# A small vision transformer layer with expert routing on eight cores, rewritten at four stages: pixels, first norm, attention, experts

**Profiler page.** One profiled execution on the slowest core, in us unless ns is written; L12 is line 12 of the kernel. 1 busy time (PEld: TensorE's weight loads), 2 busy tenths in 40 slices (PEclk: granted clock), 3 DMA queues, 4 the chain that ended last, 5 costly groups with the idle time before them and its releaser, 6 DMA issues.

```text
span 129.0 us, 2169 instructions; the slowest of 8 cores (125.2 to 129.0 us)
## 1 busy us (share of the span) xinstructions
PE 95.7 (74%) x547; PEld 74.6 (58%) x547; DVE 66.5 (52%) x173; ACT 44.4 (34%) x116; POOL 42.0 (33%) x80
## 2 busy tenths in 40 slices
PE   5919930890049999659987689999999899999300
PEld 4516610660029978558855656579898757688100
DVE  0110300032977224967975865453578788656740
ACT  0009104200001476925344352345646452522200
POOL 7500004000567049970002414312003563344620
PEclk9995896579755559999999965899999999999955
DMA  2983129242989100000000000000000000000101
GB/s 47 232 249 114 77 80 241 87 133 75 287 249 326 71 0 3 3 0 0 5 0 0 0 3 5 0 0 0 0 5 0 3 3 0 20 9 0 35 0 35
DMA packets 2529, 7.72 MB, mean 60 GB/s; under 512 B 288, under 2 KB 1087, under 8 KB 2390
## 3 DMA queue, kind: packets, MB, share of 16 engines
q1 hardware_dynamic: 2518, 7.59, 20.0%
HBM read 7.29 MB, written 0.30 MB: 59 GB/s over the span
## 4 chain that ended last, share of the span: by engine, by line
PE 51%; DMA 17%; DVE 8%; issue 6%; SPq 6%; POOL 4%; ACT 3%; POOLq 1%; DVEq 0%; ACTq 0%
DMA xt<-in_xt 17%; PE ps L748 13%; PE ps L639 11%; PE ps L676 7%; PE ps L701 6%; SPq L224 3%; DVE kz L942 3%; PE ps L685 3%; PE ps L661 3%; PE ps L712 2%; PE ps L761 2%; PE ps L616 2%; SPq L221 1%; PE ps L735 1%; POOL side L327 1%
## 5 line engine op out<-in xcount | busy, mean ns | idle before, releaser
L607 PE MATMUL ps<-wp,xT 128*111 128x256 f32 (+1 forms) x36 | 12.0, 508 | 8.7 <-ACT xT L495 5.7
L607 PEld LDWEIGHTS ps<-wp,xT 128*111 128x111 f32 (+1 forms) x36 | 8.3, 238 | 12.7 <-issue 10.2
L879 DVE BATCH_NORM_STATS2 stat<-xt 111x6 f32<-111x384 f32 (+1 forms) x6 | 3.1, 551 | 22.1 <-DMA xt<-in_xt 22.1
L676 PE MATMUL ps<-kz,qz 64*111 64x148 f32 (+1 forms) x128 | 12.1, 322 | 3.0 <-DVE prob L970 3.0
L276 POOL TENSOR_SCALAR var_eps<-mv 111x1 f32<-111x1 f32 (+1 forms) x12 | 2.8, 229 | 28.7 <-DVE mv L1013 15.3
L294 POOL TENSOR_TENSOR we_lo<-we,we_hi 128x512 fp32r<-128x512 f32 x8 | 10.5, 1335 | 4.7 <-ACT we_hi L452 4.7
L676 PEld LDWEIGHTS ps<-kz,qz 64*111 64x111 f32 (+1 forms) x128 | 8.8, 176 | 5.3 <-issue 4.8
L942 DVE TENSOR_SCALAR kz<-kT,cst 128x148 f32<-128x148 f32 (+1 forms) x16 | 8.9, 618 | 4.2 <-ACT kT L396 4.2
L639 PE MATMUL ps<-hT,wa 128*128 128x74 f32 (+1 forms) x48 | 11.0, 401 | 0.0
L639 PEld LDWEIGHTS ps<-hT,wa 128*128 128x128 f32 x48 | 10.1, 270 | 1.0 <-issue 0.9
L701 PE MATMUL ps<-vbd,pT 111*111 111x153 f32 (+3 forms) x72 | 10.0, 274 | 0.8 <-issue 0.4
(11 more groups left out here) (96 smaller groups left out, 178.2 us busy)
## 6 DMA issues: line engine op xcount, KB each, us to landing
we<-in_we SPq DMA_DIRECT2D x1, 2048.0 KB
wp<-in_wp SPq DMA_DIRECT2D x1, 768.0 KB, 7.0
wa<-in_wa SPq DMA_DIRECT2D x1, 768.0 KB, 19.8
wb<-in_wb SPq DMA_DIRECT2D x1, 768.0 KB, 9.8
xT<-in_xT SPq DMA_DIRECT2D x2, 333.0 KB, 12.3
xt<-in_xt SPq DMA_DIRECT2D x2, 333.0 KB
rows<-in_rows SPq DMA_DIRECT2D x1, 444.0 KB
xT<-in_xT SPq DMA_DIRECT2D x1, 294.0 KB, 4.6
```

Of the source, the lines that this page charges most:

```text
L607: last = pe.matmul(bank(EMBED[t])[0:XW[t], 0:D], xT[t][:, f, :], wp[:, f, :], start=(f == 0), stop=(f == FC - 1))
L676: last = pe.matmul(bank(SCORES + r)[0:m, 0:KW], qz[GROUP * r:GROUP * (r + 1), c, q0:q0 + m], kz[GROUP * r:GROUP * (r + 1), c, IMAGE0[t] + ...
```

**Starting point.**

- median of 3 runs: 133.96 us
- the profiled execution: 130.56 us, span 129.0 us on its slowest core (125.2 to 129.0 on the eight)
- TensorE products / weight loads, busy: 95.7 us (74%) / 74.6 us (58%)
- VectorE, ScalarE, GpSimd, busy: 66.5, 44.4, 42.0 us
- chain that ended last: PE 51%, DMA 17%, DVE 8%, issue 6%, SP's queue 6%, POOL 4%, ACT 3%
- read from HBM: 7.29 MB

**Task.**

```python
# x: 64 images of 3 x 96 x 96; patches of 16 x 16 -> 36 patches + 1 class token = 37 rows of an image
patches = ...                                   # (64, 36, 768)
z = layernorm(patches) * g1 + b1                # first norm
z = layernorm(z @ W_proj + b_proj) * g2 + b2    # (64, 36, 256)
h = concat([cls, z]) + pos_emb                  # (64, 37, 256)
h = layernorm(h + attention(h) @ Wo.T + bo)     # 16 heads of 16, softmax over 37 keys
# feed-forward: a second attention, and 8 experts of which each row takes its best 2
gate = softmax(h @ W_gate + b_gate)             # (.., 8)
combine = gate, with all but the two largest set to 0
moe = sum_e combine[e] * (h @ W_experts[e] + b_experts[e])    # W_experts (8, 256, 256)
h = layernorm(h + attention2(h) + moe)
```

**Patch.**

- Pixels are loaded once, rows on partitions, and turned on TensorE (18 transposes); the copies out of PSUM apply the gain. Row-wise transfers are padded to 80, 112 and 112 rows, the output too. The constants go over ScalarE's queue.
- First norm: (-mean, deviation, deviation) of a row become three rows, and one product with (sums, offset sums, bias) adds the correction into the projection's own PSUM group.
- Attention goes by pairs of images (4 a layer), one image at partitions 0 to 36, the other at 64 to 100, all 16 heads in one softmax. Values are projected straight with keys on partitions, in pieces of 37 x 128. The outputs come out turned, in blocks of 32 partitions, with the softmax's sums by products with ones.
- Experts: the gate's weights are spread over the partitions by a product, VectorE multiplies the turned tokens of all 296 rows by them, ScalarE and GpSimd split the product in high and low part, and TensorE adds all 8 experts up in two PSUM banks. The sum is turned back before the last norm.

Each function with a `+` replaces its counterpart of before; the lines removed are left out but for a few.

```diff
@@ constants @@
+PADDED = tuple(-(-m // 16) * 16 for m in ROWS)
+MOST = max(PADDED)
+PAIRS = B // 2
+PT = 2 * S
+UPPER = 64
+BOTH = UPPER + S
+HP = HEADS // 2
+HC = HP // DC
+BATCHES = (((0, 1), (2,)), ((0, 1), (2,)))
+RING = 3
...
@@ block.sync @@
-            sp.dma_start(cst[:, :], a["cst"]).then_inc(in_cst, 16)
-            pixels_turned(0)
-            sp.dma_start(wp[:, :, :], a["wp"]).then_inc(in_wp, 16)
-            pixels_turned(1)
-            pixels(0)
...
+    def pixels(t):
+        m = PADDED[t]
+        sp.dma_start(xr[0:m, t, :], a["xr"][t, 0:m, :]).then_inc(in_x[t], 16)
+    pixels(0)
+    patch_weights(0)
+    patch_weights(1)
+    pixels(1)
+    pixels(2)
+    sp.dma_start(rows[:, :, :], a["rows"]).then_inc(in_rows, 16)
...
+    sp.dma_start(be[:, :], a["be"]).then_inc(in_be, 16)
+    sp.dma_start(we[:, :, :], a["we"]).then_inc(in_we, 16)
@@ block.gpsimd @@
+    def deviation(t):
+        m = ROWS[t]
+        pool.wait_ge(mean_made, t + 1)
+        pool.tensor_scalar(ve[0:m, t:t + 1], mvx[0:m, t, GAIN_ROW + 1:GAIN_ROW + 2], EPS, 1.0, ALU.add, ALU.mult
+                           ).then_inc(ve_made, 1)
+        pool.wait_ge(ve_made, t + 1)
+        pool.tensor_tensor(mvx[0:m, t, GAIN_ROW + 1:STATS_END], ve[0:m, t:t + 1].to_broadcast([m, 2]),
+                           half[0:m, 0:1].to_broadcast([m, 2]), ALU.pow).then_inc(dev_made, 1)
+    def weighted_lo(e):
+        r = e % RING
+        pool.wait_ge(xhi_made, e + 1)
+        if e >= RING:
+            pool.wait_ge(ex_ps, DC * (e - RING + 1))
+        pool.tensor_tensor(xw_lo[:, r, :, :], xw[:, r, :, :], xw_hi[:, r, :, :].bitcast(F32), ALU.subtract
+                           ).then_inc(xlo_made, 1)
+    def add_attended(p):
+        n0 = PT * p
+        pool.wait_ge(o_sb, pair_no(1, p) + 1)
+        pool.wait_ge(tT_sb, TILES + TILES_OF_PAIR[p][-1] + 1)
+        pool.tensor_tensor(bT[:, :, n0:n0 + PT], tT[1][:, :, n0:n0 + PT], aT[1][:, :, n0:n0 + PT], ALU.add
+                           ).then_inc(b_made, 1)
@@ block.scalar @@
+    def probs_out(L, p, h):
+        act.wait_ge(p_ps, half_no(L, p, h) + 1)
+        if L == 1:
+            act.wait_ge(o_ps, half_no(0, p, h) + 1)
+        src = bank(PROBS[L][p][h])[0:BOTH, :].rearrange("p (k i q) -> p k i q", k=HC, i=2)[:, :, :, 0:S]
+        act.activation(pT[:, p, HC * h:HC * (h + 1), :].rearrange("p k (i q) -> p k i q", i=2), src, ACT.Copy
+                       ).then_inc(p_sb, 1)
+    def round_weighted(e):
+        act.wait_ge(xw_made, e + 1)
+        if e >= RING:
+            act.wait_ge(ex_ps, DC * (e - RING + 1))
+        act.activation(xw_hi[:, e % RING, :, :], xw[:, e % RING, :, :], ACT.Copy).then_inc(xhi_made, 1)
...
+    experts_hi(0)
+    keys_out(0, 1)
+    experts_hi(1)
+    queries_out(0, 1)
+    exps(0, 0)
...
@@ block.tensor @@
+    def turn_pixels(t, k):
+        m = ROWS[t]
+        if k == 0:
+            pe.wait_ge(in_x[t], 16)
+        b = PIXELS[t][k]
+        take(b, *((pixd_sb, t + 1) if k == 0 else (pixa_sb, 2 * t + 2)))
+        for f in range(4 * k, (4, FC)[k]):
+            last = pe.transpose(bank(b)[:, (f - 4 * k) * m:(f - 4 * k + 1) * m], xr[0:m, t, f * P:(f + 1) * P], ident[0:m, 0:m])
+        last.then_inc(pix_ps, 1)
+    def shift(t):
+        m = ROWS[t]
+        pe.wait_ge(st_sb, t + 1)
+        if t == 0:
+            pe.wait_ge(sums_sb, 1)
+            pe.wait_ge(in_bp, 16)
+        pe.matmul(bank(EMBED[t])[0:m, 0:D], st3[GAIN_ROW:STATS_END, t, 0:m], sums[GAIN_ROW:STATS_END, :],
+                  start=False, stop=True, skip_group_check=True).then_inc(u_ps, 1)
+    def values(L, p):
+        b, w = VALUES[L][p], (wa, wb)[L]
+        pe.wait_ge(tT_sb, TILES * L + TILES_OF_PAIR[p][-1] + 1)
+        if p == 0:
+            pe.wait_ge((in_wa, in_wb)[L], 16)
+        take(b, v_sb, 2 * (pair_no(L, p) + 1))
+        for i in range(2):
+            n0 = S * (2 * p + i)
+            for c in range(DC):
+                for g in range(2):
+                    q0 = UPPER * g
+                    last = pe.matmul(bank(b)[q0:q0 + S, i * P:(i + 1) * P], tT[L][:, c, n0:n0 + S],
+                                     w[:, c, 2 * D + P * g:2 * D + P * (g + 1)], start=(c == 0), stop=(c == DC - 1))
+        last.then_inc(v_ps, 1)
+    def scores(L, p):
+        b = batch_of_pair(L, p)
+        pe.wait_ge(q_sb, DC * (batch_no(L, b) + 1))
+        pe.wait_ge(kz_sb, DC * (batch_no(L, b) + 1))
+        take(SCORES[0], sub_made, RG * pair_no(L, p) + 1)
+        take(SCORES[1], sub_made, RG * pair_no(L, p) + 2)
+        for c in range(DC):
+            for i in range(2):
+                n0 = S * (2 * p + i)
+                for r in range(RG):
+                    rows_of = slice(UPPER * r, UPPER * (r + 1))
+                    last = pe.matmul(bank(SCORES[r])[UPPER * i:UPPER * i + S, c * KW:(c + 1) * KW], qT[rows_of, c, n0:n0 + S],
+                                     kz[rows_of, c, 2 * p + i, :], start=True, stop=True)
+        last.then_inc(s_ps, 1)
+    def turn_probs(L, p, h):
+        pe.wait_ge(exp_made, pair_no(L, p) + 1)
+        if L == 0 and p == 0 and h == 0:
+            pe.wait_ge(probs_zero, 1)
+        b = PROBS[L][p][h]
+        take(b, p_sb, half_no(L, p, h) + 1)
+        for k in range(HC):
+            two = prob[:, p, 2 * (HC * h + k):2 * (HC * h + k) + 2, :].rearrange("p s w -> p (s w)")[:, 0:BOTH]
+            last = pe.transpose(bank(b)[0:BOTH, P * k:P * k + BOTH], two, ident[0:BOTH, 0:BOTH])
+        last.then_inc(p_ps, 1)
+    def attend(L, p, h):
+        pe.wait_ge(p_sb, half_no(L, p, h) + 1)
+        if h == 0:
+            pe.wait_ge(v_sb, 2 * (pair_no(L, p) + 1))
+            if L == 0 and p == 0:
+                pe.wait_ge(ob_made, 3)
+            take(OUT, o_sb, pair_no(L, p) + 1)
+        o = bank(OUT)
+        for i in range(2):
+            for k in range(HC):
+                pe.matmul(o[32 * k:32 * (k + 1), h * PT + i * S:h * PT + (i + 1) * S], vbd[:, 2 * p + i, HC * h + k, :],
+                          pT[:, p, HC * h + k, i * S:(i + 1) * S], start=True, stop=True)
+        for k in range(HC):
+            last = pe.matmul(o[32 * k:32 * (k + 1), (DC + h) * PT:(DC + h + 1) * PT], ob[:, :], pT[:, p, HC * h + k, :],
+                             start=True, stop=True)
+        last.then_inc(o_ps, 1)
+    def spread_weights(e):
+        pe.wait_ge(c_sb, TILES)
+        if e == 0:
+            pe.wait_ge(sel_made, 1)
+        take(SPREAD[e], xw_made, e + 1)
+        pe.matmul(bank(SPREAD[e])[:, 0:NTOK], selw[:, e, :], combS[0:LO_ROW + E, :], start=True, stop=True).then_inc(sp_ps, 1)
+    def experts(e):
+        pe.wait_ge(xlo_made, e + 1)
+        pe.wait_ge(welo_made, DC * (e // 2 + 1))
+        terms = [(w, x, i) for w, x in ((we_hi, xw_hi), (we_lo, xw_hi), (we_hi, xw_lo)) for i in range(DC)]
+        for c in range(DC):
+            for k, (w, x, i) in enumerate(terms):
+                last = pe.matmul(bank(SUM[c])[:, 0:NTOK], w[:, i, e * D + c * P:e * D + (c + 1) * P], x[:, e % RING, i, :],
+                                 start=False, stop=(e == E - 1 and k == len(terms) - 1))
+            last.then_inc(ex_ps, 1)
+    def turn_back(t):
+        m, n0 = ROWS[t], ROW0[t]
+        pe.wait_ge(y_sb, DC)
+        take(BACK[t], yn_made, t + 1)
+        for c in range(DC):
+            last = pe.transpose(bank(BACK[t])[0:m, c * P:(c + 1) * P], yT[:, c, n0:n0 + m], ident)
+        last.then_inc(y_ps, 1)
...
+    scores(1, 3)
+    experts(0)
+    turn_probs(1, 2, 0)
+    spread_weights(3)
+    attend(1, 1, 0)
...
+    attend(1, 3, 0)
+    experts(4)
+    spread_weights(7)
+    experts(5)
+    attend(1, 3, 1)
+    experts(6)
+    experts(7)
+    turn_back(0)
@@ block.vector @@
+    def gained(t):
+        m = ROWS[t]
+        dve.wait_ge(pix_ps, 2 * t + 1)
+        gain = cst[:, C_GO:C_GO + 8].rearrange("p (f g) -> p f g", g=2)[:, :, 0:1]
+        dve.tensor_tensor(xT[t][:, 0:4, 0:m], bank(PIXELS[t][0])[:, 0:4 * m].rearrange("p (f n) -> p f n", f=4),
+                          gain.to_broadcast([P, 4, m]), ALU.mult).then_inc(pixd_sb, 1)
+    def less_max(L, p):
+        u = pair_no(L, p)
+        dve.wait_ge(s_ps, u + 1)
+        if L == 1:
+            dve.wait_ge(p_ps, half_no(0, p, 1) + 1)
+            dve.wait_ge(sub_made, RG * (pair_no(0, p) + 1))
+        for r in range(RG):
+            s8 = bank(SCORES[r])[0:BOTH, 0:HP * S].rearrange("p (h k) -> p h k", k=S)
+            m8 = mx[:, p, HP * r:HP * (r + 1)]
+            dve.tensor_reduce(m8, s8, AX.X, ALU.max).then_inc(max_made, 1)
+            dve.wait_ge(max_made, RG * u + r + 1)
+            dve.tensor_tensor(prob[:, p, HP * r:HP * (r + 1), 0:S], s8, m8.unsqueeze(2).to_broadcast([BOTH, HP, S]), ALU.subtract
+                              ).then_inc(sub_made, 1)
+    def divide(L, p):
+        dve.wait_ge(o_ps, half_no(L, p, 1) + 1)
+        if L == 1:
+            dve.wait_ge(o_sb, pair_no(0, p) + 1)
+        o = bank(OUT)[:, 0:2 * DC * PT].rearrange("p (g c q) -> p g c q", g=2, c=DC)
```

(210 more changed lines are left out.)

1344 lines of the change are left out of this document (531 added, 813 removed).

**After the run.** The kernel now needs 9.9% less time.

The rewritten kernel takes 118.93 us (median of 10 runs, 118.38 to 119.81) beside 133.66 us before (10 runs, 131.12 to 141.37). The ratio is 0.9007, 95% interval 0.877 to 0.9244: faster by about a tenth, where 109 us was forecast. Medians here are of all executions, while the ratios leave out those in which one die ran longer than the other at a lower granted clock; so 0.9007 is not 118.93 divided by 133.66.

A forecast was written before the change was run, and what follows sets the result against it. The prediction took the front as bound by DMA and the rest by TensorE. It summed 134 - 17 - 3 + 5 - 8 = 111 us, with less idle between units taking it to 109, range 99 to 120.

The forecast's parts named there:

- the sign: Whole kernel: the change makes it faster, chance 0.93, against 0.03 within 2% and 0.04 slower.
- Front: Before attention: pixels loaded once in rows of a multiple of 16 start attention near 20 us, not 37; 17 us back.
- Experts: TensorE's expert products: 96 of 296 columns and ten spreads take about 15 us against 17.9, so 3 us less.
- GpSimd's split: Expert weights on GpSimd: 1.5 us for each expert, just under TensorE's 1.9 an expert.
- Values and outputs: Attention on TensorE: values become 64 short products, outputs 192 tiny ones where 36 stood; 5 us more together.
- VectorE's lighter load and a body without a slow start: Body: fewer masks, no picking on VectorE and no slow-clock start give back 8 us.
- 2 more from less idling: Between units: less idle time takes the forecast from 111 to 109 us.
- Tail of 9.5 us stays: End of kernel: the tail stays at 9.5 us, as the turning back replaces the adds.
- The rival: Tiny products at score-product price (30 us for outputs) and experts waiting for routing and split: 137 us; slower given 0.04.

**Why the forecast of 109 us had the sign right and the size too large.**

**The main cause of the measured gain is the row count of the pixel transfers.** Padding them from 74 and 111 rows to 80 and 112, alone, in the old kernel, takes it from 130.31 to 117.0 us on one chip, 13.3 us; the whole rewriting gained 14.7 us on its own chip (133.66 to 118.93). With 74 and 111 rows put back in the rewritten kernel it takes 127.29 us, 3 us less than the old kernel on the same chip.

**The main cause of the miss is a body that got longer.** The rewritten kernel was forecast at 109 us and took 118.93. The stage from the first tokens to the last expert product went from 81.9 to 88.6 us, where about 74 was forecast (81.9 - 3 + 5 - 8 - 2). Most of that is one idle hole of TensorE in the first attention and the low clock behind it: with the hole filled by four useless products the kernel takes 110.39 us instead of 117.41 on one chip.

The Trainium skill, "DMA: Bandwidth & Descriptors", section "Why a DMA increments its semaphore by 16 and not by 1", says that a transfer is spread over the largest number of engines up to 16 that divides its outermost dimension. By that rule 74 rows get 2 engines, 111 rows get 3, and 80 and 112 rows get 16. The traces of the old kernel agree as far as they go: 27% of the engines' time busy and 88 GB/s between 10 and 20 us with 111 rows, all of it and 259 GB/s with 112. How many engines one transfer used stands in no row.

Step by step:

1. **Front: attention starts near 20 us instead of 37, 17 us back.** Right. The first tokens are turned at 20.55 us, 16.8 earlier. About 12 of them are the padding's (25.5 us with the padding alone in the old kernel); the other 5 are the rewritten front's, one copy of the pixels turned on TensorE. One reading was too broad: the engines were 27% busy in the row from 10 to 20 us, and 38% (120 GB/s) over the whole wait from 8.94 to 31.23 us.

2. **Experts: 96 products of 296 columns in place of 72 of 512, 3 us less on TensorE.** Too large. At full clock 12 products of 296 columns take 1.83 us, so 96 take 14.6; eight spreads of the weights at 0.33 add 2.6. That is 17.3 against 17.9 for the 72 wide ones: a gain of half a microsecond. GpSimd's split, forecast at 1.5 us an expert, takes 1.45 and keeps up: TensorE waited at most 0.1 us before the experts' products.

3. **Values and outputs: 5 us more, by many tiny products.** The count was right and its price wrong. Outputs: products of 37 and 74 columns on 32 output partitions take 0.27 + 0.13 us for 24 instructions at full clock, 17 ns each; all 16 groups come to 6.4 us, while the old outputs held 6.4% of the old chain, 8.3 us. Values: 1.00 us for a pair of images, 8.0 in all, against about 8.7 for the old projection and its turns (an estimate from the old core 5: 32 turns at 0.69 us for six, and a third of the projections). Two more items were left at nothing and about cancel. The score products halved (0.64 us for 8 instead of 0.94 for 6, so 5 us less over 64), and the turns of the probabilities grew: 64 at 0.53 us for four, 8.5 us in all, where 36 at 0.30 for three took 3.6. By these prices TensorE's work in the body, experts included, fell by about 3 us, where 2 more was forecast.

4. **VectorE's lighter load and a body without a slow start: 8 us back, and 2 more from less idling.** This is the step that failed: the 10 us did not come, and the body took 6.7 more. VectorE is busy 64.9 us instead of 66.5: the picks and the masks of the values left it, but eight reciprocals of 128 x 148 came, at 1.08 us each, 8.6 in all. With copies in their place, which leaves the attention's division out, the kernel takes 114.07 us instead of 117.41 on the same chip. Worse, one of its key products is held up while GpSimd splits the expert weights: a product of 444 columns took 5.57 us beside 0.61 at best. TensorE stood idle for 3.7 us, and within that hole its granted clock fell from 1.00 (2.4 GHz) to 0.50 (1.2 GHz). The forecast priced VectorE's work alone and not beside GpSimd's. The old kernel had a milder hole at this place, 2.55 us on its slowest core, with the clock at 1.00 through it. Nor did the slow-clock stretch of the body go away: the old kernel's slowest core had 0.51 from 37.4 to 48 us, the new one's 0.55 from 38 to 62 us.

   Two runs show what the hole costs. With GpSimd's split held back until the keys are spread, nothing else changed, the two products take 1.14 us instead of 6.09, the kernel 109.41 us and the body 76.7; the unchanged one, not timed on that chip, took 118.93 and 117.41 us on two others. With the hole left but filled by four products of zeros, it takes 110.39 us instead of 117.41 on the same chip, and the body 80.2 instead of 88.0. VectorE is as late as before there, so those 7.0 us are not the wait's; the slowest core's mean clock went from 0.787 to 0.907. Most of that is the slowest cores': the median core gained 1.4 us. Without the hole the kernel thus takes the 109 us of the forecast, but in part by luck: TensorE's work came out about 5 us below its terms, and a low stretch of the clock, which the forecast had given up, is still there (0.72 from 40 to 50 us and 0.50 from 50 to 60 with the split held back).

   The Trainium skill, "GPSIMD Engine Reference", section "1. Specifications", names the SBUF interfaces as shared with VectorE, with contention when a VectorE instruction has two SBUF inputs. The traces agree: 6.09 us for two such products beside GpSimd's row of five operations, 1.14 us for the same two alone. That the second input is what matters is not shown: the old kernel's key products, TENSOR_SCALAR with one tensor, took up to 1.47 us beside the same split and at most 0.45 in the second layer.

   The Trainium skill, "TensorE: Matmul & The Clock Gate", section "Why this matters for your kernels", advises against idle gaps between bursts of products because the clock falls back. The trace of core 0 agrees: from 38 to 46 us the clock is 1.00 with the gap filled and 0.50 without.

5. **Tail of 9.5 us stays.** 8.1 us: turning the sum back and taking the statistics straight from PSUM is 1.7 us shorter than scaling on ScalarE and three additions on GpSimd.

**The rival did not come about.** It let the tiny products cost 78 ns an instruction, 30 us in all, and the experts wait for routing and split, so that the kernel reached 137 us. The outputs' instructions cost 17 ns each, 6.4 us in all, and the experts' products waited at most 0.1 us.

The sum as measured: front -16.8, body +6.7, tail -1.7, so 129.0 becomes 117.2 us of span. The cores of one execution differ by up to 10 us with the same work, by how long each stays at the low clock, and the slowest sets the time; that spread was in no term of the forecast. What decides it from core to core was not settled.

**What to carry to other kernels.**

Look at how full the DMA engines are while something waits for a transfer; if they are a quarter busy, try the shape of the transfer before rewriting what stands behind it (here 13.3 us for a few padded rows). Full engines don't clear the shape: with the old row counts in the rewritten kernel they were full from 10 to 20 us, with other loads, and the pixels still came late. When work moves between VectorE and GpSimd, price the pairs that will run side by side, and not each alone. A hole of a few microseconds in a dense TensorE stage can cost more afterwards than during it; if it can't be closed, cheap filler products may pay (here 7.0 us on the slowest core, 1.4 on the median one).

**What the runs showed of the hardware that I had not expected.**

- A VectorE product with two SBUF inputs was stretched from 0.61 to 5.57 us and ended only after five GpSimd operations in a row had. The old kernel's products with one tensor input, beside GpSimd operations of 1.3 us each, were stretched to at most 1.47 us each.
- 3.6 us of products of zeros in an idle hole made the kernel 7.0 us faster. On core 0 the clock was then 1.00 also from 80 to 100 us, where it was 0.74 without them.
- RECIPROCAL of 128 x 148 from PSUM takes 1080 ns where a copy of the same form takes 312. The Trainium skill, "VectorE: DVE Perf Modes", section "First, the fixed hardware budget", says that the reciprocal is an iterative division, which fits.
- TensorE instructions on 32 output partitions, of 37 and 74 columns, run at 17 ns each in groups of 16 and 8 at full clock.
- In the first profile four of the eight cores held a granted clock of 0.81 from about 22 us on, between its two levels of 0.50 and 1.00. No core did in the profiles of the six experiments, the unchanged kernel's on another chip among them; its cause is open.
